# Attention scores from stacks of two heads on the two row halves of TensorE, with the negated maxima in a pass of their own

**Profiler page.** The page is one execution under the profiler, slowest core; times in us unless marked ns, Lnnn a source line. Parts: engine busy times, 40 slices in busy tenths (PEclk is TensorE's granted clock), DMA queues, the critical chain, the costliest instruction groups (busy, mean ns, idle before and its releaser), DMA issues.

```text
span 259.2 us, 4306 instructions; the slowest of 8 cores (252.2 to 259.2 us)
## 1 busy us (share of the span) xinstructions
PE 220.2 (85%) x1594; PEld 104.7 (40%) x1594; DVE 185.3 (71%) x490; ACT 151.8 (59%) x206; POOL 30.6 (12%) x37
## 2 busy tenths in 40 slices
PE   0299999699897889787799999999999999989752
PEld 0296445345477678342333333333333333322110
DVE  4588988343839648799888789987989886813136
ACT  1367510564753662344467678677785766988652
POOL 7000000000012460250000000000200020700200
PEclk9999999689999999999599999999999999999995
DMA  6910006993000038401105000058100800008301
GB/s 176 270 56 4 0 3 97 136 135 61 3 0 4 0 126 177 74 0 59 68 3 126 3 1 2 5 129 25 11 2 5 28 4 3 2 3 28 69 0 62
DMA packets 6764, 12.67 MB, mean 49 GB/s; under 512 B 2296, under 2 KB 5304, under 8 KB 6616
## 3 DMA queue, kind: packets, MB, share of 16 engines
q1 hardware_dynamic: 6744, 12.41, 27.7%
HBM read 6.46 MB, written 2.41 MB: 34 GB/s over the span
## 4 chain that ended last, share of the span: by engine, by line
PE 55%; DVE 21%; issue 10%; DMA 7%; ACT 3%; POOL 2%; SPq 1%; POOLq 1%; DVEq 0%; ACTq 0%
PE ps L1101 20%; PE ps L1201 10%; PE ps L999 6%; PE ps L1029 5%; DVE arena L1633 5%; DVE arena L1637 4%; DMA par<-par_in 3%; DMA arena<-q_dram 3%; PE ps L967 3%; PE ps L1044 2%; PE ps L1196 2%; DVE bn L1349 1%; PE ps L1095 1%; DVE arena L1749 1%; DMA k_dram<-arena 1%
## 5 line engine op out<-in xcount | busy, mean ns | idle before, releaser
L897 ACT ACTIVATE arena<-ps,exp_scale 128x768 f32<-128x768 f32 (+1 forms) x96 | 83.5, 912 | 33.3 <-PE ps L1101 32.4
L1637 DVE TENSOR_REDUCE arena<-ps 128x1 f32<-128x392 f32 x164 | 84.1, 559 | 14.4 <-PE ps L1101 13.6
L1101 PE MATMUL ps<-arena 128*128 128x392 f16 (+2 forms) x384 | 81.6, 339 | 7.9 <-DVE arena L1633 3.2
L1101 PEld LDWEIGHTS ps<-arena 128*128 128x128 f16 x384 | 31.9, 99 | 69.7 <-DVE arena L1637 29.4
L1201 PE MATMUL ps<-arena 128*32 128x400 f32 (+1 forms) x384 | 41.4, 504 | 0.3 <-ACT arena L897 0.3
L967 PE MATMUL ps<-par 128*128 128x128 f32 x160 | 22.5, 301 | 1.7 <-DVE tot L1365 1.7
L1029 PE MATMUL ps<-arena 96*128 96x392 f16 x96 | 20.6, 372 | 2.7 <-ACT arena L776 2.0
L967 PEld LDWEIGHTS ps<-par 128*128 128x128 f32 x160 | 21.0, 212 | 3.0 <-DVE tot L1365 2.1
L776 ACT ACTIVATE arena<-ps,arena 128x784 int16<-128x784 f32 x16 | 14.5, 913 | 9.0 <-PE ps L1029 8.8
L677 ACT ACTIVATE root<-tot 128x1 f32<-128x1 f32 (+1 forms) x8 | 1.6, 203 | 29.0 <-DVE tot L1365 29.0
L650 POOL TENSOR_TENSOR arena<-arena 128x784 f32<-128x784 f32 x3 | 5.6, 1853 | 107.7 <-DMA arena<-arena 107.7
(11 more groups left out here) (174 smaller groups left out, 221.3 us busy)
## 6 DMA issues: line engine op xcount, KB each, us to landing
arena<-arena SPq DMA_DIRECT2D x32, 84.2 KB, 2.6
arena<-k_dram SPq DMA_DIRECT2D x8, 196.0 KB
arena<-q_dram SPq DMA_DIRECT2D x4, 392.0 KB
arena<-w_in SPq DMA_DIRECT2D x1, 1152.0 KB, 11.2
x<-x_in SPq DMA_DIRECT2D x2, 392.0 KB, 4.4
q_dram<-arena SPq DMA_DIRECT2D x4, 196.0 KB, 2.3
k_dram<-arena SPq DMA_DIRECT2D x4, 196.0 KB, 2.3
par<-par_in SPq DMA_DIRECT2D x1, 621.0 KB, 7.8
```

Of the source, the lines that this page charges most:

```text
L897: nc.scalar.activation(probs[f % 2][:, 2 * pair:2 * pair + 2, 0:Q_COLS[c]], two(2 * place, Q_COLS[c]), ACT.Exp, scale=exp_scale[:, 0:1]).t ...
L1101: return nc.tensor.matmul(to[0:rows, :], stationary, moving, start=start, stop=stop)
L1637: v.tensor_reduce(mx[img % 2][:, c, unit:unit + 1], ps[:, max_bank(n + c), 0:CH], AX.X, ALU.max).then_inc(s_max_taken, 1)
```

**Timings so far.**

| what | value |
|---|---|
| time, median of 3 | 260.73 us |
| the profiled execution's own time | 260.98 us |
| span of the slowest core in it | 259.2 us (cores: 252.2 to 259.2) |
| busy: TensorE, VectorE, ScalarE, GpSimd | 220.2, 185.3, 151.8, 30.6 us |
| loads of weights | 104.7 us, overlapping the matmuls |
| chain that ended last | TensorE 55%, VectorE 21%, issue 10%, DMA 7% |

**Computes.**

```python
x = x + L0(gn(x)); x = x + L1(gn(x)); x = x + L2(gn(x))   # dynamic 3x3 conv, quantised 3x3 conv, DCT
x = x + L3(gn(x))
# L3, after its own group norm; xs is (B, 784, 64)
q, k, v = split((xs @ w_proj.T + b_proj).reshape(B, 784, 4, 48), 3)
attn = softmax(einsum('bihk,bjhk->bijh', q, k) * 4.0, axis=2)   # over j
h = einsum('bjhk,bijh->bihk', v, attn).reshape(B, 784, 64) @ w_out.T + b_out
h = h * sigmoid(h) + xs
```

**Modification.** The stacks of q and k now take 128 rows: heads 0 and 2 lie on rows 0-63, heads 1 and 3 on rows 64-127. Two heads' matmuls are issued next to each other on the two row halves, into different banks. A unit of maxima is now two heads against one half of the keys, where it was one head against both halves. The negated maxima go to a tile of their own (`minus`, two buffers), and a second pair of matmuls, with a constant as weights (`unit_k`), adds them to the scores. The rows that were zeroed on ScalarE and GpSimd fall away; `minus` is zeroed on GpSimd. Each image's stacks take three DMAs in place of four. Warm-up matmuls are added: 8 in the quantised convolution, 1 before each unit of maxima of the lead after the first turn, 4 at the start of the ring.

```diff
@@ -92,7 +92,8 @@
 
 
 
-ROWS_L, ROWS_ALL = DK * 4, DK * 4 + 2
+ROWS = DK * 4
+MINUS_AT = ROWS - 2
 
 
 def build(nc, x_in, params, w0_in, w1_in, out, q_dram, k_dram):
...
@@ -220,8 +220,9 @@
 
 
 
-        qs = [part([128, NH, T], F16) for _ in range(4)]
-        ks = [part([128, NH, T], F16) for _ in range(4)]
+        qs = [part([128, NH // 2, T], F16) for _ in range(4)]
+        ks = [part([128, NH // 2, T], F16) for _ in range(4)]
+        minus = [part([128, NH // 2, T], F16) for _ in range(2)]
         vs = [part([KT, NKT, NH, 2 * DK]) for _ in range(4)]
         v_rest = part([128, 4, 2 * DK])
         xs = [part([128, T]) for _ in range(NP)]
...
@@ -379,8 +380,8 @@
             return n - len(FIRST) + NP + 1
 
 
-        def spare_rows(a):
-            return a[ROWS_L:128].rearrange("p h t -> p (h t)").bitcast(F32)
+        def rows_of(h):
+            return slice(ROWS * (h % 2), ROWS * (h % 2 + 1))
 
 
         BANK_ACC, BANK_MAX, MAX_BANKS = 4, 5, 3
@@ -405,6 +406,18 @@
             return jt if c == 0 else NKT + 2 + jt
 
 
+        def max_tile(v):
+            later, w = divmod(v, UNITS0)
+            pair, rest = divmod(w, 2 * TILES0)
+            return later * TILES0 + rest // 2, pair, rest % 2
+
+
+        def max_column(v, g):
+            it, pair, c = max_tile(v)
+            later, i = divmod(it, TILES0)
+            return UNITS0 * later + 2 * TILES0 * g + TILES0 * pair + i
+
+
         def half_end(half):
             img, c = divmod(half, 2)
             return NM * img + (UNITS0, NM)[c]
...
@@ -447,9 +460,9 @@
 
 
         W_BANKS = 0, 1
-        WARM_BANK = 2
+        WARM_BANK, L1_WARM_BANK = 2, 7
         WARM = {"before the taps": 12, "before L0": 8, "before L1": 10, "before L2 of the second pair": 10, "its mean": 6, "before q and k": 8,
-                "before the second rows": 7, "before the stacks": 8, "second mean": 6, "second scale": 5}
+                "first L1 rounding": 8, "maximum": 1, "ring": 4, "before the second rows": 7, "before the stacks": 8, "second mean": 6, "second scale": 5}
         COLUMN_BANKS = 0, 6
 
 
@@ -466,17 +479,18 @@
 
 
         def stack(eng, p, im):
-            q, k = (to[2 * p + im][0:ROWS_L].rearrange("p h t -> p (h t)") for to in (qs, ks))
+            q, k = (to[2 * p + im].rearrange("p h t -> p (h t)") for to in (qs, ks))
             for part in range(2):
-                eng.dma_start(k[part:ROWS_L:2], k_dram[p, im, :, part].unsqueeze(1).to_broadcast([DK, 2, NH * T])
+                src = k_dram[p, im, :, :, part].rearrange("g d t -> (g d) t")
+                eng.dma_start(k[part:128:2], src.unsqueeze(1).to_broadcast([2 * DK, 2, NH // 2 * T])
                               ).then_inc(s_stack[2 * p + im], 16)
-            eng.dma_start(q, q_dram[p, im].rearrange("d n t -> (d n) t").unsqueeze(1).to_broadcast([2 * DK, 2, NH * T])
-                          ).then_inc(s_stack[2 * p + im], 16)
+            src = q_dram[p, im].rearrange("g d n t -> (g d n) t")
+            eng.dma_start(q, src.unsqueeze(1).to_broadcast([4 * DK, 2, NH // 2 * T])).then_inc(s_stack[2 * p + im], 16)
 
 
         def store_part(eng, p, part, of):
             eng.wait_ge((s_high_part, s_low_part)[part], 2 * p + of + 1)
-            to = (q_dram, k_dram)[of][p, :, :, part].rearrange("i d (h t) -> (i d) h t", h=NH)
+            to = (q_dram, k_dram)[of][p, :, :, :, part].rearrange("i g d (h t) -> (i g d) h t", h=NH // 2)
             eng.dma_start(to, (q_parts, k_parts)[of][:, part, :]).then_inc(s_stored[of], 16)
 
 
...
@@ -512,31 +526,25 @@
             def minus_max(half):
                 img, c = divmod(half, 2)
                 sp.wait_ge(s_max_taken, nth_t(half) + 1)
-                rows = qs[img][ROWS_L:ROWS_ALL, :, :]
+                rows = minus[img % 2][MINUS_AT:MINUS_AT + 4, :, :]
                 for i in range(TILES0):
                     at = (c * TILES0 + i) * 128
                     sp.dma_start(rows[:, :, at:at + 128], negm[i:2 * UNITS0:TILES0, :]).then_inc(s_minus_max[c], 16)
                 if c == 1:
-                    sp.dma_start(rows[:, :, QT * 128:T],
-                                 negm[2 * UNITS0:2 * UNITS0 + 2, :].rearrange("k (h t) -> k h t", h=NH)
-                                 [:, :, 32 - QREST:32]).then_inc(s_minus_max[c], 16)
-
-            def ones(img):
-                sp.wait_ge(s_blank[img], 2)
...
@@ -628,11 +635,9 @@
                 add_xs(p)
                 pool.wait_ge(s_pool_sums, p + 1)
                 if p == 0:
-                    for img in range(2, B):
-                        for a in (qs, ks):
-                            nc.gpsimd.memset(spare_rows(a[img]), 0.0).then_inc(s_blank[img], 1)
-                    for img in range(2, B):
-                        pool.wait_ge(s_blank[img], 2)
+                    for a in minus:
+                        nc.gpsimd.memset(a.rearrange("p h t -> p (h t)").bitcast(F32), 0.0).then_inc(s_minus_clear, 1)
+                    pool.wait_ge(s_minus_clear, 2)
 
 
             for of, (full, parts) in enumerate(((q32, q_parts), (k32, k_parts))):
...
@@ -711,12 +716,6 @@
                 act.wait_ge(s_bound_top, 1)
                 nc.scalar.activation(bound_diag[:, :], P("ident")[0:2, 0:2], ACT.Copy, scale=bound_top[:, 0:1]
                                      ).then_inc(s_bound_diag, 1)
-
-
-            def blank(img):
-                for a in (qs, ks):
-                    nc.scalar.activation(spare_rows(a[img]), zeros[ROWS_L:128, 0:1].to_broadcast([128 - ROWS_L, NH * T // 2]),
-                                         ACT.Copy).then_inc(s_blank[img], 1)
 
 
             def exponentials():
...
@@ -962,9 +959,9 @@
 
 
 
-            def keep_clock(n, bank=WARM_BANK):
+            def keep_clock(n, bank=WARM_BANK, at=0):
                 for _ in range(n):
-                    nc.tensor.matmul(ps[:, bank, 0:128], P("ident"), P("ident"), start=True, stop=True)
+                    nc.tensor.matmul(ps[:, bank, at:at + 128], P("ident"), P("ident"), start=True, stop=True)
 
 
             def l0_transpose(p):
@@ -1019,6 +1016,8 @@
                 im, g = divmod(u, NG)
                 pe.wait_ge(s_shift[p][im][g], 32)
                 if 8 * p + u >= 2:
+                    if 8 * p + u == 2:
+                        keep_clock(WARM["first L1 rounding"], L1_WARM_BANK, 128)
                     pe.wait_ge(s_rounded, 8 * p + u - 1)
                 elif u == 1:
                     pe.wait_ge(s_x_l0, NP - 1)
@@ -1109,26 +1108,25 @@
                 return max_bank(n)
 
 
-            def max_chunk(m, c):
+            def max_unit(m):
                 img, v = divmod(m, NM)
-                bank = free_bank(nth_chunk(m, c))
+                banks = [free_bank(nth_chunk(m, n)) for n in range(2)]
                 q, k = qs[img], ks[img]
-                if v < NM - 1:
-                    later, w = divmod(v, UNITS0)
-                    h, it = w // TILES0, later * TILES0 + w % TILES0
-                    last = columns(ps[:, bank, 0:CH], 128, q[:, h, it * 128:(it + 1) * 128],
-                                   k[:, h, c * CH:(c + 1) * CH])
-                else:
-
-                    for h in range(NH):
-                        last = nc.tensor.matmul(ps[32 * h:32 * (h + 1), bank, 0:CH], q[:, h, T - 32:T],
-                                                k[:, h, c * CH:(c + 1) * CH], start=True, stop=True,
-                                                tile_position=(0, 32 * h))
-                last.then_inc(s_max_chunk, 1)
-
-            def max_unit(m):
-                for c in range(2):
-                    max_chunk(m, c)
+                for n, bank in enumerate(banks):
+                    if v < NM - 1:
+                        it, pair, c = max_tile(v)
+                        rows = rows_of(n)
+                        last = nc.tensor.matmul(ps[:, bank, 0:CH], q[rows, pair, it * 128:(it + 1) * 128],
+                                                k[rows, pair, c * CH:(c + 1) * CH], start=True, stop=True,
+                                                tile_position=(ROWS * n, 0))
+                    else:
+
+                        for h in range(NH):
+                            rows = rows_of(h)
+                            last = nc.tensor.matmul(ps[32 * h:32 * (h + 1), bank, 0:CH], q[rows, h // 2, T - 32:T],
+                                                    k[rows, h // 2, n * CH:(n + 1) * CH], start=True, stop=True,
+                                                    tile_position=(ROWS * (h % 2), 32 * h))
+                    last.then_inc(s_max_chunk, 1)
 
 
             def max_t(half):
@@ -1155,10 +1153,8 @@
                 last.then_inc(s_score, 1)
 
 
-            def out_product(place, img, halfway=lambda: None):
+            def out_product(place, img):
                 for c in range(2):
-                    if c == 1:
-                        halfway()
                     for im in range(2):
                         for at in range(0, C, 32):
```

(111 more changed lines are left out.)

**Outcome.** Change in run time: +1.8%.

The changed kernel takes 266.74 us (median of 4 runs, 266.41 to 267.0) against 262.02 us of the kernel before beside it: ratio 1.0183, 95% interval 1.0103 to 1.0264. It is slower, by 1.0 to 2.6%. Its profiled execution has a span of 264.6 us on the slowest core, and its cores lie closer together: 261.1 to 264.6 us, where they were 252.2 to 259.2.

What follows compares the result with a forecast made beforehand. The prediction took TensorE as the ring's limit before the change and VectorE after it. It summed 3 us from the ring and 3 + 1 us from the clock, 7 us off 260.7, to 254 us, between 247 and 263.

Steps and rivals of the forecast that it cites:

- Row tiles let two matmuls run at once: Attention ring: heads on rows 0-63 and 64-127 run two matmuls at once; maxima take one slot in place of two.
- TensorE's work falls to 1.85 us per two units: Attention ring: TensorE's time for two units falls from 2.20 to about 1.85 us, the weighing staying at 0.78 us.
- VectorE becomes the limit: Attention ring: VectorE limits two units to 2.10 to 2.15 us, saving some 3 us over 39 pairs of units with maxima.
- The last image has no maxima left and gains nothing: Last image of the ring: it has no maxima, so the change gains nothing there.
- The warm-ups bring 4 us by holding the clock: Clock dips in the quantised convolution and at the ring's start: added warm-up matmuls gain 3 us and 1 us.
- The strongest case for the other side: Ring: six weight loads a unit for four, if not hidden, add about 8 us, giving 264 us; slower had chance 0.14.

**Why the prediction was wrong.**

The main cause of the slowdown is the coupled hand-over of banks. The change issues the two maxima matmuls of a unit as a pair in front of the weighing, and the pair waits for two free banks of three. A pair then can't start before VectorE has emptied the first bank of the pair ahead, and VectorE has nothing to reduce until the pair has run. One turn of the ring, two units, took 2.47 us where it had taken 2.20. With the pair alone put into the kernel before, without any row tile, the kernel took 270.65 us beside 260.63; with the pair alone taken apart in the changed kernel, it took 255.92 us beside the same 260.63.

The pairing and the second pass act together: with the pass left out and the pair kept the turn was 2.34 us; with the pass kept and the pair taken apart it was 2.07. Only the second is shorter than before. No run tells apart what the pair's place in front of the weighing does and what its joint wait does.

The prediction had 3 us less in the ring and 4 us less by the clock, 254 us in all. Between the slowest cores of the two profiles the part up to the 13th unit of the first image (the first milestone) became 2.1 us shorter, the three images from there to the 13th unit of the fourth 5.6 us longer (98.3 for 92.7), and the rest 1.9 us longer.

Point by point:

- Row tiles let two matmuls run at once: right. Pairs follow each other at 0.16 to 0.17 us with weight loads of 93 to 96 ns hidden behind them. "Up to 2x" for a contraction of at most 64 is what the Trainium skill states in "TensorEngine Tiling (Array Packing)", section Theoretical Speedup; the trace agrees for the maxima. For the scores it brings nothing, because their second pass fills the slot that it frees.
- TensorE's work falls to 1.85 us per two units: right but for 0.05 us. In the changed kernel's trace it is 0.28 us for a pair and the change to the weighing, 0.78 for the weighing, and five pairs at 0.17, together 1.9 us.
- VectorE becomes the limit, the turn becomes 2.10 to 2.15 us and the ring gains 3 us: this is the step that failed. The turn was 2.47 us. The prediction saw that three banks are handed over in order, but counted a reduction at about 0.5 us, its share when reductions follow back to back, and a change over from engine to engine at next to nothing. In a closed loop each link counts with its latency: 0.57 us for a single reduction, 0.13 to the matmul behind it, 0.34 until the pair has ended and the tiling has changed, 0.78 for the weighing, 0.43 for both passes of the scores, 0.21 until the next maxima can be reduced: 2.46 us. VectorE, busy 72.0 of 85 us before, was taken as the next limit; the limit was the latency of both engines together, and VectorE was busy only 69.2 of 85 us after.
- The last image has no maxima left and gains nothing: right in that it does not gain and does not lie in the loop, but it lost by the clock. Behind the last milestone cores 0, 2, 4 and 6, with a mean granted clock of 0.66 to 0.90 from 245 to 250 us, took 27.1 us; cores 1, 3, 5 and 7, at 1.00 there, took 25.4, and the kernel before 25.0 to 25.2. On core 0 a weighing of eight matmuls took 1.56 us at half clock (250.61) and 0.88 at full (253.00). Before the clock fell, TensorE was busy 2.04 of 4 us (244 to 248 us) and stood still for 2.02 us behind an addition of GpSimd; core 1, which kept its clock, was busy 2.92 of the same 4 us. The prediction had no term for this.
- The warm-ups bring 4 us by holding the clock: near in size in the kernel before, and half of it in the changed one. Put alone into the kernel before they held 1.00 on all cores in both windows and took it from 260.63 to 257.48 us. In the changed kernel the first milestone of the slowest core moved by only 2.1 us, to 139.2. The loop already runs in the units before it: with the pair taken apart in the ring it stood at 135.5 to 136.7 us. And cores 0, 4 and 7 had a mean granted clock of 0.88 from 106 to 120 us, with their milestone at 138.6 to 139.2; the others had 1.00 and 137.3 to 138.4, still behind the 134.3 of the undisturbed core 0 before.
- The strongest case for the other side named weight loads that are not hidden, and 264 us. The time came out on that side, the mechanism did not: the loads stayed hidden. (Its own sum, 0.09 us over 79 units, is 7 us and not 8.)

"Tiling speeds up TensorE but not PSUM evacuation" is a sentence of the same page of the Trainium skill, section PSUM Bottleneck. The trace agrees, as a reduction of one bank took 560 ns on average where it had taken 559, and the runs go further: with 72.5 us of TensorE and 69.2 of VectorE busy in 85, neither was saturated, and the order of release between them set the time.

With the pair taken apart, 255.92 us against 257.48 us for the old layout with the same warm-ups: what row tiles, second pass and all bring here is about 1.6 us, a difference of two medians on one chip whose intervals against the kernel before overlap. In the three images it is more, 89.5 us against 92.7. Part of it is lost again in the last image, where four of the eight cores of the kernel with the pair taken apart had a clock dip and took 27.0 to 28.3 us, and all cores of the other 25.0 to 25.3.

**What to carry to other kernels.**

When an operation is made quicker by issuing it in pairs, count its buffers in pairs too. Three banks let single matmuls run at a turn of 2.20 us, but made each pair wait for a reduction of the pair just ahead. What helped here was to keep one of the pair on each side of the long work behind it; a fourth bank was not tried. And when two engines pass buffers to each other, add the latencies around the loop, with durations of instructions that stand alone, before comparing busy times. Here the loop came to 2.46 us, TensorE's work to 1.9 and four reductions back to back to 2.1, and the turn was 2.47. Look also at TensorE's clock in the stretches in which it now waits: the dips in the last image made 27.1 us of 25.4.

**What the hardware showed that was not expected.**

- A change of tiling costs TensorE about 0.1 us here. On core 0 of the changed kernel a matmul pair is followed by one of the same tiling after 0.16 to 0.17 us (169.51 to 169.67), and by the weighing's column tiles after 0.28 us (170.58 to 170.86). The Trainium skill says in "TensorEngine Tiling (Array Packing)", Key Properties, that changing the tiling mode drains TensorE; the trace agrees, with this size.
- An exponential of 128x800 took 927 ns with its scale read per partition and 838 ns with a constant in its place (the changed kernel without its second pass). The values differed too, so the operand as the cause is likely but was not tried by itself.
- On cores 1, 5 and 7 of the changed kernel the three images took 100.0 us and not 98.3. There a small cast of VectorE began 0.02 to 0.03 us behind an addition of GpSimd and ended with it, after 1.85 to 1.87 us; on the other cores the cast came just ahead of the addition and took 0.17. Core 1 and core 0:

```profile
210.66 1.85 POOL L655 TENSOR_TENSOR arena<-arena 128x784 f32<-128x784 f32 x1 [27.39 <-DMA arena<-arena]
210.68 1.87 DVE L1707 CAST arena<-arena 128x12 f32<-128x12 f16 x1
...
211.48 0.17 DVE L1707 CAST arena<-arena 128x12 f32<-128x12 f16 x1
```
